# The first chunk's row of negated maxima written by two engines instead of by a transfer, in an attention and MLP block

### What is the reference?

```python
xn = layernorm(x)                                   # x: (8, 512, 128)
q, k, v = proj(xn)                                  # 16 heads of 8
attn = einsum('bhld,bhrd->bhlr', q, k) * scale
rel  = einsum('bhld,lrd->bhlr', q, dist_emb[clip(r - l, -64, 8) + 64]) * scale
out  = softmax(attn + rel) @ v ; out = out @ Wo.T + bo
h = relu((xn @ Win + bin)[..., None] * W1 + b1)     # 64 x 16
g = einsum('btmh,mh->btm', h, W2) + b2
result = x + out + g @ Wout + bout
```

### What does the change do?

Chunk 0's maxima are turned by eight matmuls into two rows, on partitions 0 and 32, and VectorE and ScalarE each copy one straight into `qbd` (its row moves from offset 48 to 32 in each half, and the third part of the diagonal and of the keys moves up by one partition). The transfers of row 0 are gone. Units 0 to 3 stand at steps 6 to 9, step 10 has no unit, and unit 4 and all behind it stand where they stood. The two idle matmuls of step 6 are gone.

```diff
-MROW = 3 * 2 * D
+MROW = 2 * 2 * D
+def part_row(g, a):
+    return 64 * g + 2 * D * a + (1 if 2 * D * a >= MROW else 0)
...
+def unit(k):
+    i = k - AHEAD
+    return i + 1 if i + 1 < LT else i if i >= LT else None
...
+        def first_row(op, s):
+            src = ps[32 * s:32 * s + 1, PLAN["row", 0][0]].rearrange("m (x h j) -> m h x j", h=HG, j=J)
+            return op(qbd[64 * s + MROW:64 * s + MROW + 1, :, :, 0:CH].rearrange("m s r (x j) -> m (s r) x j", j=J), src)
...
-                for c in range(NCH):          # SyncE: the transfers of the rows
+                for c in range(1, NCH):
...
                         pe.wait_ge(a_free if what == "max" else w_free, n + 1)
+                        if before == ("row", 0):
+                            pe.wait_ge(c_first, 1)
...
                         if i % LT == 0:
-                            pe.wait_ge(d_m[c % 2], 16 * 2 * (c // 2 + 1))
+                            if c:
+                                pe.wait_ge(d_m[c % 2], 16 * 2 * ((c - 1) // 2 + 1))
+                            else:
+                                pe.wait_ge(w_free, 1)
+                                pe.wait_ge(c_first, 1)
...
                     pe.wait_ge(a_free, 2 * GC * (c + 1))
+                    if c == 0:
+                        for u in range(GC):
+                            for s in range(2):
+                                m = nc.tensor.matmul(ps[32 * s:32 * s + 1, bank, u * P:(u + 1) * P], mcol[:, c, u % 2, s, u // 2:u // 2 + 1], ident16[:],
+                                                     start=(u == 0), stop=True, skip_group_check=True, tile_position=(0, 32 * s))
+                        m.then_inc(w_full, 1)
+                        return
...
-                    if k in (3, 5, 6):        # TensorE: keep_busy(2, bank)
+                    if k in (3, 5):
...
-                    i = k - AHEAD
+                    i = unit(k)
+                    if i is None:
+                        i = -1
...
+                    if c == 0:                # VectorE: row(c)
+                        dve.wait_ge(c_qbd0, 1)
+                        first_row(nc.vector.tensor_copy, 0).then_inc(w_free, 1)
+                        return
...
-                for k in range(RELU0 // 2):   # ScalarE
-                    mlp_relu(k)
+                mlp_relu(0)
+                mlp_relu(1)
+                act.wait_ge(w_full, 1)
+                act.wait_ge(c_qbd0, 1)
+                first_row(nc.scalar.copy, 1).then_inc(c_first, 1)
+                mlp_relu(2)
+                mlp_relu(3)
                 act.wait_ge(v_full, 1)
```

More of the change, by code:

```diff
@@ L246, in build @@
         p_half, c_blk, c_norm, c_oT, c_bvb = sem("p_half"), sem("c_blk"), sem("c_norm"), sem("c_oT"), sem("c_bvb")
+        c_first = sem("c_first")
         w_full, w_free, o_full, o_ev = sem("w_full"), sem("w_free"), sem("o_full"), sem("o_ev")
@@ L277, in load_diagonal @@
                 for r in range(2):
-                    row = 64 * g + 2 * D * a + D * r
+                    row = part_row(g, a) + D * r
                     eng.dma_start(qbd[row:row + D, :, r], q_d[x][g, :, r].rearrange("s d q -> d s q")).then_inc(d_qbd, 16)
@@ L282, in load_keys @@
             for g in range(2):
-                row = 64 * g + 2 * D * a
+                row = part_row(g, a)
                 eng.dma_start(kst[row:row + 2 * D, :, k0:k1], k_d[x][g, :, :, k0:k1].rearrange("s r k -> r s k")).then_inc(landed, 16)
@@ L688, in row @@
                     dve.wait_ge(w_full, c + 1)
-                    if c >= 2:
-                        dve.wait_ge(d_m[c % 2], 16 * 2 * (c // 2))
+                    if c == 0:
+                        dve.wait_ge(c_qbd0, 1)
+                        first_row(nc.vector.tensor_copy, 0).then_inc(w_free, 1)
+                        return
+                    if c >= 3:
+                        dve.wait_ge(d_m[c % 2], 16 * 2 * ((c - 1) // 2))
                     src = ps[0:GC, PLAN["row", c][0], 0:2 * P]
```

### What does the profiler show before the change?

One profiled execution on the slowest core, in us unless ns is written; L12 is line 12 of the kernel. 1 busy time (PEld: TensorE's weight loads), 2 busy tenths in 40 slices (PEclk: granted clock), 3 DMA queues, 4 the chain that ended last, 5 costly groups with the idle time before them and its releaser, 6 DMA issues.

```text
span 87.5 us, 4139 instructions; the slowest of 8 cores (85.6 to 87.7 us)
## 1 busy us (share of the span) xinstructions
PE 74.3 (85%) x1665; PEld 48.4 (55%) x1665; DVE 58.4 (67%) x125; ACT 52.7 (60%) x71; POOL 50.8 (58%) x53
## 2 busy tenths in 40 slices
PE   2999978897768889999889899889999995899720
PEld 1333644444245775677667667667666683767610
DVE  3177588998899776869897677899755682000440
ACT  2407796399969678675767685473744448538000
POOL 6980224999999999999999829998000000000000
PEclk9999999999999999999999999999999999659995
DMA  0828013587140000000000000000000000200001
GB/s 2 208 62 245 10 60 94 163 186 194 38 95 18 12 0 8 0 7 0 8 0 7 1 7 0 0 12 0 7 1 7 0 8 6 84 7 0 0 0 30
DMA packets 4161, 3.48 MB, mean 40 GB/s; under 512 B 816, under 2 KB 4016, under 8 KB 4144
## 3 DMA queue, kind: packets, MB, share of 16 engines
q1 hardware_dynamic: 3104, 2.30, 9.8%
q10 hardware_dynamic: 1040, 0.93, 4.1%
HBM read 2.23 MB, written 0.98 MB: 37 GB/s over the span
## 4 chain that ended last, share of the span: by engine, by line
PE 62%; DVE 17%; issue 12%; ACT 5%; DVEq 0%; ACTq 0%
PE ps L519 15%; DVE mcol L792 11%; PE ps L577 8%; PE ps L421 8%; PE ps L499 6%; PE ps L486 6%; PE ps L439 5%; PE ps L474 4%; ACT prob L882 3%; PE ps L571 2%; DVE mrow L692 1%; PE ps L591 1%; PE ps L603 1%; PE ps L586 1%; PE ps L532 1%
## 5 line engine op out<-in xcount | busy, mean ns | idle before, releaser
L792 DVE TENSOR_REDUCE mcol<-ps 128x1 f16<-128x512 f32 x64 | 41.1, 686 | 8.9 <-PE ps L439 8.6
L882 ACT ACTIVATE prob<-ps 128x1024 f32<-128x1024 f32 x32 | 32.4, 1024 | 19.3 <-PE ps L499 13.0
L519 PE MATMUL ps<-prob,vrow 128*16 128x128 f32 x512 | 18.3, 282 | 0.4 <-ACT prob L882 0.3
L296 POOL TENSOR_TENSOR bq<-bqc,m4h 128x512 f16<-128x512 f16 x16 | 16.2, 1038 | 0.0
L421 PE MATMUL ps<-kh,bd 64*128 64x24 f16 (+32 forms) x126 | 12.6, 272 | 2.4 <-DVE mcol L792 2.0
L519 PEld LDWEIGHTS ps<-prob,vrow 128*16 128x16 f32 x512 | 12.8, 100 | 2.6 <-issue 1.4
L577 PE MATMUL ps<-idle 128*128 128x512 f16 x25 | 8.7, 505 | 1.6 <-DVE idle L732 1.6
L387 POOL TENSOR_TENSOR relu<-relu 128x1024 f32<-128x1024 f32 (+2 forms) x6 | 8.7, 1450 | 0.9
L486 PE MATMUL ps<-qbd,kst 64*128 64x64 f16 x224 | 8.2, 191 | 0.8 <-ACT prob L882 0.3
L851 ACT ACTIVATE relu<-s_in,lw 128x256 f32<-128x256 f32 x16 | 8.9, 591 | 0.0
L289 POOL TENSOR_TENSOR bd<-qnh,m8h 128x512 f16<-128x512 f16 x7 | 7.2, 1039 | 2.1 <-DVE bd L289 2.1
(11 more groups left out here) (91 smaller groups left out, 69.5 us busy)
## 6 DMA issues: line engine op xcount, KB each, us to landing
lw<-late SPq DMA_DIRECT2D x1, 440.0 KB, 4.4
base<-x SPq DMA_DIRECT2D x2, 128.0 KB, 3.5
qbd<-q_heads_hi SPq DMA_DIRECT2D x8, 32.0 KB
kst<-keys_hi ACTq DMA_DIRECT2D x4, 64.0 KB, 2.9
qbd<-mrow SPq DMA_DIRECT2D x16, 1.0 KB
out<-base SPq DMA_DIRECT2D x4, 64.0 KB, 1.6
traw<-toep_raw SPq DMA_DIRECT2D x1, 224.0 KB, 2.6
ew<-early ACTq DMA_DIRECT2D x1, 203.5 KB, 3.5
```

What stands on the lines that cost most here:

```text
L296: return op(to[:, b0:b1], frm.unsqueeze(3).broadcast_to(shape), m4h[:].unsqueeze(1).unsqueeze(1).broadcast_to(shape), ALU.mult)
L519: m = nc.tensor.matmul(ps[32 * (h % 4):32 * (h % 4) + VW, bank, at:at + P], vrow[:, rt, h], prob[:, lt % 2, rt, :, h], start=(n == 0 and f ...
L792: nc.vector.tensor_reduce(mcol[:, k // GC, u % 2, s, u // 2:u // 2 + 1], ps[:, PLAN["max", 2 * k + n][0]], AX_X, ALU.max, negate=True).the ...
L882: nc.scalar.activation(dst, src, ACT.Exp, scale=SCALE).then_inc(e_done, 1)
```

### How long did it take before?

| | |
|---|---|
| time, median of 3 runs (lowest to highest) | 89.51 us (89.48 to 89.79) |
| the profiled execution: its time, the span on the page | 89.4 us, 87.5 us (cores 85.6 to 87.7 us) |
| TensorE busy | 74.3 us (85%) |
| VectorE busy | 58.4 us (67%) |
| of it the 64 maxima (line 792) | 41.1 us, 686 ns each |
| ScalarE busy, of it exponentials (line 882) | 52.7 us, 32.4 us |
| GpSimd busy | 50.8 us (58%) |

### What happened to the run time?

The kernel now needs 1.9% more time.

| | before | after |
|---|---|---|
| time, median of 4 runs (lowest to highest) | 89.5 us (89.12 to 89.79) | 90.91 us (90.61 to 91.28) |
| ratio | | 1.019 (95% interval 1.0145 to 1.0236) |
| the profiled execution: its time, spans of the cores | 89.4 us, 85.6 to 87.7 us | 90.96 us, 87.2 to 89.0 us |
| TensorE's granted clock, mean of each core | 0.968 to 1.000 | 0.933 to 0.981 |

The account below looks back on a forecast made before the run. VectorE was taken to bound 22 to 30 us, with chunk 1's row copy deciding; 0.15 us plus about 0.15 to 0.2 us put everything behind it 0.3 us later: 89.8 us, range 89.1 to 90.4 us.

Parts of the forecast that it names:

- no time is to be had between 22 and 30 us: From 22 to 30 us VectorE is the bound and TensorE runs ahead, so moving score work one step earlier shortens nothing itself.
- all hangs on when chunk 1's row is copied: Chunk 1's row transfer is unchanged, so only its VectorE copy at 26.36 us matters; it comes 0.3 us later.
- the sum that ends with the maxima of step 7: Row's matmuls 0.15 us, plus about 0.15 to 0.2 us from step 7's maxima coming 0.1 to 0.3 us after VectorE is ready.
- the first units wait for the late query parts: The first two units, ahead of step 7's keys, wait for late query parts and ScalarE's values: start about 23.3 us.
- a landing nearer 24 us: Case in which the late query parts arrive nearer 24 us: the kernel takes 90.3 us.
- The costs of the row itself: VectorE's chunk 0 copy near 0.67 against 0.41 us, mostly absorbed by idle time; eight matmuls replacing two, 0.15 us more.
- The forecast 0.15 us from it: Eight small matmuls replace two that took 0.27 us; estimated 0.15 us more, delaying step 5's maxima.
- The way to the other side: Light step 10 lets TensorE enter step 11 ahead, partly saving waits of 0.56 and 0.27 us: 89.1 us or less; faster 0.18.

### Why was the prediction wrong?

Each step forms the scores of one pair of max tiles on TensorE and takes their maxima on VectorE. A unit is the second scoring of 64 queries against 128 keys; the four units of a chunk wait for the chunk's row of negated maxima. VectorE copies chunk 1's row behind the first maximum of step 8, whose scores TensorE forms.

The main cause: a step earlier, the first units stand in TensorE's program ahead of their inputs, with the scores of the next maxima behind them. On the slowest core TensorE waited 0.84 us for the first unit's inputs and 1.09 us, ahead of unit 2, for the first exponential, and step 6's two idle matmuls (0.60 us) were gone. This cost twice. Directly, chunk 1's row was copied at 27.54 instead of 26.35 us (medians of the eight cores), 1.2 us later; the three cores whose clock was still full at that time show it too, at 27.43 to 27.58 us. And TensorE, busy 1.7 of the 4.0 us from 22 to 26 us (2.8 on the same core of before), had its granted clock halved, from 2.4 to 1.2 GHz, for 3.4 to 6.9 us between 25.8 and 34.2 us on every core of the profile; from chunk 1's row to chunk 3's took 14.49 instead of 13.58 us, 0.9 us more. Together chunk 3's row came 2.1 us later, and chunk 7's still 2.1 us (71.86 against 69.76 us). Some of this came back at the very end: from the issue of the last store to the end of the span each core needs 1.9 instead of 2.3 us, as seven of eight do when the new row is used with the units in their old steps. That leaves 1.6 us, near the 1.4 us of the times.

Two experiments show the two parts. With the maxima of steps 7 to 9 formed ahead of that step's unit, the four cores whose clock held copied chunk 1's row at 26.64 us by the median, so the order is what made it late. And seven idle matmuls in the gaps brought the ratio from 1.019 to 1.003 (0.9981 to 1.0076); on the five cores where the clock then held, chunk 1's row still came at 27.71 us, but chunk 3's came 13.72 us behind it; the same number at the start left the clock halved and the ratio at 1.018. By the rows the halved clock is thus 0.8 to 0.9 us of the 2.1 us, and the later row the rest. By the times its share is uncertain: the ratio leaves little of the loss, the median of all ten executions (90.58 us, against 89.85 us for the kernel before on that chip) leaves half. The Trainium skill, "TensorE: Matmul & The Clock Gate", section "What's actually happening", says of the gate that "the default state is throttled, and activity releases the throttle"; the traces agree in that the clock fell on all eight cores behind the thin stretch, and on only three of eight where idle matmuls filled it.

Point by point:

- That no time is to be had between 22 and 30 us, because VectorE bounds that stretch, was not contradicted: no kernel with the early units was measurably faster than before.
- That all hangs on when chunk 1's row is copied held for that part of the loss. Its size failed: forecast were 0.3 us, measured 1.2 us by the medians. The step that failed is the sum that ends with the maxima of step 7, put 0.1 to 0.3 us late. They were 0.31 us late on the slowest core; but behind them unit 2 waited 1.09 us for the first exponential, with the keys of step 8 behind it in order, and VectorE idled another 0.98 us ahead of the maximum that the row's copy stands behind. The prediction gave this wait no term: it never followed ScalarE past the values' copy, where four activations of 2.08 us put the first exponential at 24.82 us. With them moved behind later exponentials, the first one began at 24.23 us on one core, but chunk 1's row came only 0.3 us sooner by the medians, six of eight cores still fell to half the clock, and the ratio stayed at 1.018: they are part of the wait, not the main cause.
- The clock had no term either, and it cost the other 0.9 us. The prediction says nothing of the two idle matmuls of step 6, which the change takes out; they had filled part of a stretch that the change then made thinner. With the maxima formed ahead of the early units, the four cores that held the clock copied chunk 3's row at 40.45 us and span 86.2 to 86.7 us (the cores of before 85.6 to 87.7 us), the other four copied it at 42.14 us and span 87.3 to 90.2 us; the ratio, set by the slowest core, was 1.017.
- That the first units wait for the late query parts was right, their start near 23.3 us was early: 23.6 to 24.6 us over the cores, 0.72 to 0.75 us behind the last recorded arrival of these parts on each. Even the 90.3 us forecast for a landing nearer 24 us was too little.
- The costs of the row itself were right in size, 0.68 us for VectorE's copy and 0.39 us for the eight matmuls (0.12 us more than the two), but cost nothing in the end: with the row alone, and the units in their old steps, the kernel took 89.36 us, ratio 0.992 (0.9868 to 0.9965), with chunk 1's row no later than before. The forecast 0.15 us from it did not arrive.
- The way to the other side, that a light step 10 lets TensorE run ahead, came out as a wait: with the gaps filled TensorE was through early and stood 0.97 us for chunk 1's transfer, where it had stood 0.27 us. Steps that wait for the same row can't be gained by emptying the one before.

Four things stay open. Which of the seven idle matmuls count, the two of step 6 or the five new ones, and why the clock fell on three of eight cores in spite of them. Why the end of the program is 0.5 us shorter with the new row. And whether the maxima first together with filled gaps would keep the time of before, which wasn't tried.

### What carries over to other kernels?

Before taking work or idle matmuls out of a stretch that another engine bounds, look at what TensorE still does there: gaps of about 1 us in a row, which the prediction priced at nothing, were followed here by half the clock for 3.4 to 6.9 us. When a consumer of some data moves ahead, follow the whole program of the engine that produces the data, and ask what stands behind the consumer in its own engine's order. And to read what idle instructions do, run a control that has the same number of them elsewhere.

### What did the runs show of the hardware?

- The clock fell on the slowest core although no gap from 22 to 26 us was longer than 1.09 us, and the same program parts the cores: with the maxima first, four of eight held 1.00 from 20 to 36 us and four did not.
- Copying 512 elements on one partition took 0.68 us on VectorE and 0.57 us on ScalarE; on 128 partitions a maximum over 512 elements took VectorE 0.67 us, and a copy of 512 elements each took ScalarE 0.59 us. One partition saved next to nothing.
- TensorE's stalls inside the value matmuls (a run of 32 took 1.44 us with one, 1.07 us or less without) move with what stands ahead of them in its stream: seven more idle matmuls and three waits at the start brought the stretch from chunk 6's row to chunk 7's to 7.03 us on all eight cores (7.23 to 7.72 us in the change), and lengthened that from chunk 4's to chunk 5's to as much as 8.27 us (7.5 us). The time did not change with it.
